# Two attention layers on one core: the order of TensorE's scans, fills and products rewritten

## What was changed

Both layers now take TensorE's order from a written series; before, only layer 1 did, and layer 0's was worked out by a formula. The number of scans, fills, products and turns of the maxima is the same. Layer 0's order was, with S a scan, F a fill, m the turn and [..] a burst: F S F [p4 p5] S F S m S F F [0 1] S F S F S F [2 3] S F.

```diff
-BURSTS = {1: [("prev", 4), ("prev", 5)], 5: [("own", 0), ("own", 1)], 8: [("own", 2), ("own", 3)]}
 SCAN, FILL, ROWS = "scan", "fill", "m"
-SERIES = [SCAN, FILL, FILL, ("prev", 10), ("prev", 11),
-          FILL, SCAN, FILL, ("prev", 12),
-          SCAN, FILL, SCAN, FILL, ("own", 0), ("own", 1),
-          FILL, SCAN, SCAN, FILL, FILL, ("own", 2), ("own", 3),
-          SCAN, ROWS, FILL, SCAN, FILL, ("own", 4), ("own", 5),
-          SCAN, FILL, FILL, SCAN, ("own", 6), ("own", 7),
-          FILL, SCAN, SCAN, FILL, FILL, ("own", 8), ("own", 9),
-          FILL, SCAN]
+SERIES = ([FILL, SCAN, FILL, SCAN, FILL, ("prev", 4), ("prev", 5),
+           SCAN, ROWS, SCAN, FILL, FILL, SCAN, ("own", 0), ("own", 1),
+           FILL, SCAN, SCAN, FILL, FILL, ("own", 2), ("own", 3),
+           FILL, SCAN],
+          [FILL, SCAN, ("prev", 10), ("prev", 11),
+           FILL, SCAN, SCAN, FILL, FILL, ("prev", 12),
+           SCAN, FILL, SCAN, FILL, ("own", 0), ("own", 1),
+           FILL, SCAN, SCAN, FILL, FILL, ("own", 2), ("own", 3),
+           ROWS, SCAN, FILL, SCAN, FILL, ("own", 4), ("own", 5),
+           FILL, SCAN, SCAN, FILL, FILL, ("own", 6), ("own", 7),
+           FILL, SCAN, FILL, SCAN, ("own", 8), ("own", 9),
+           FILL])
...
-        self.ORDER = []
-        if L0:
-            n = 0
-            for p, place in enumerate(self.PLACES):
-                upto = self.NS * (p + 1) // self.NP
-                self.ORDER += [("item", i) for i in range(n, upto)] + [place] + BURSTS.get(p, [])
-                n = upto
-        else:
-            scans, places = iter(range(self.NS)), iter(self.PLACES)
-            for x in SERIES:
-                self.ORDER.append(("item", next(scans)) if x == SCAN else next(places) if x in (FILL, ROWS) else x)
...
+        scans, places = iter(range(self.NS)), iter(self.PLACES)
+        self.ORDER = [("item", next(scans)) if x == SCAN else next(places) if x in (FILL, ROWS) else x for x in SERIES[layer]]
...
```

More of the change, by code:

```diff
@@ L525, in __init__ @@
         self.UNIT_OF = {h: u for u, hs in enumerate(self.UNITS) for h in hs}
-        self.ORDER = []
-        if L0:
-            n = 0
-            for p, place in enumerate(self.PLACES):
-                upto = self.NS * (p + 1) // self.NP
-                self.ORDER += [("item", i) for i in range(n, upto)] + [place] + BURSTS.get(p, [])
-                n = upto
-        else:
-            scans, places = iter(range(self.NS)), iter(self.PLACES)
-            for x in SERIES:
-                self.ORDER.append(("item", next(scans)) if x == SCAN else next(places) if x in (FILL, ROWS) else x)
-            assert [x for x in SERIES if x in (FILL, ROWS)].index(ROWS) == self.ROWS_AT
-            assert next(scans, None) is None and next(places, None) is None
+        scans, places = iter(range(self.NS)), iter(self.PLACES)
+        self.ORDER = [("item", next(scans)) if x == SCAN else next(places) if x in (FILL, ROWS) else x for x in SERIES[layer]]
+        assert [x for x in SERIES[layer] if x in (FILL, ROWS)].index(ROWS) == self.ROWS_AT
+        assert next(scans, None) is None and next(places, None) is None
         assert sorted(kb for what, kb in self.ORDER if what in ("prev", "own")) == list(range(self.NKB))
```

## The computation

```
# layer 0: keys are context and latents together, 1601 + 256
kmat, v = split((concat(ctx, x) @ kv_w + kv_b))
attn = softmax(where(mask, einsum(q, kmat) / 16, -inf))
x    = mlp(rmsnorm(einsum(attn, v) @ out_w + out_b + x)) + x
# layer 1: keys are the context, 1601
attn = softmax(einsum(q1, k1) / sqrt(8) + mask)
x    = layernorm(einsum(attn, v1) @ Wo + bo + x)
```

## Baseline

| what | value |
|---|---|
| median of 3 runs | 1862.61 us (1861.05 to 1865.82) |
| profiled execution, its own time | 1861.63 us |
| its span | 1859.9 us |
| TensorE (PE) busy | 1636.1 us, 88% |
| VectorE (DVE) busy | 1432.3 us, 77% |
| ScalarE (ACT) busy | 1266.4 us, 68% |
| exponentials, L1234 | 1050.4 us busy |
| row maxima, L1353 and L1357 | 825.6 and 350.7 us busy |
| products, L1139 | 559.1 us busy |
| scans, L1089; fills, L1127 and L1123 | 446.5; 419.1 and 126.6 us busy |

### Its profile

One profiled execution on the slowest core, in us unless ns is written; L12 is line 12 of the kernel. 1 busy time (PEld: TensorE's weight loads), 2 busy tenths in 40 slices (PEclk: granted clock), 3 DMA queues, 4 the chain that ended last, 5 costly groups with the idle time before them and its releaser, 6 DMA issues. The chain is left out here.

```text
span 1859.9 us, 39004 instructions
## 1 busy us (share of the span) xinstructions
PE 1636.1 (88%) x14676; PEld 696.9 (37%) x14676; DVE 1432.3 (77%) x1690; ACT 1266.4 (68%) x1864; POOL 246.1 (13%) x596
## 2 busy tenths in 40 slices
PE   6998579999968997499999999999999999999966
PEld 4666134444433442033333333333333333333326
DVE  4776556667635664789999999999999999999927
ACT  2343157667655673178888888888888888888870
POOL 3544301101111111200000000000000000000002
PEclk9999589999989999589999999999999999999998
DMA  6998755555512321212222222222222222221101
GB/s 182 284 291 232 187 110 116 108 108 112 115 55 72 122 88 34 49 29 42 41 41 41 41 41 41 41 42 40 40 39 39 40 40 41 42 42 40 31 22 47
DMA packets 227122, 147.27 MB, mean 79 GB/s; under 512 B 160021, under 2 KB 202133, under 8 KB 226918
## 3 DMA queue, kind: packets, MB, share of 16 engines
q1 hardware_dynamic: 219622, 127.05, 29.6%
q0 software_dynamic: 7296, 17.57, 3.2%
HBM read 103.72 MB, written 36.60 MB: 75 GB/s over the span
## 5 line engine op out<-in xcount | busy, mean ns | idle before, releaser
L1234 ACT ACTIVATE a_probs<-a_psum 128x1024 f32<-128x1024 f32 (+2 forms) x1376 | 1050.4, 806 | 228.3 <-PE a_psum L1127 108.0
L1353 DVE TENSOR_REDUCE a_m_two<-a_psum 128x1 f32<-128x1024 f32 (+1 forms) x768 | 825.6, 1109 | 182.5 <-PE a_psum L1089 178.5
L1139 PE MATMUL a_psum<-a_probs,a_values 128*32 128x256 f32 (+1 forms) x8192 | 559.1, 388 | 0.1
L1089 PE MATMUL a_psum<-a_keys,a_queries 48*128 48x512 bf16 (+2 forms) x2560 | 446.5, 339 | 95.2 <-DVE a_m_two L1353 34.8
L1127 PE MATMUL a_psum<-a_queries,a_keys 50*128 50x512 bf16 (+1 forms) x1664 | 419.1, 387 | 36.8 <-ACT a_probs L1234 34.1
L1357 DVE TENSOR_REDUCE a_m_two<-a_psum 128x2 f32<-128x1024 f32 (+1 forms) x320 | 350.7, 1113 | 5.5 <-PE a_psum L1089 2.6
L1139 PEld LDWEIGHTS a_psum<-a_probs,a_values 128*32 128x32 f32 (+1 forms) x8192 | 211.6, 109 | 235.5 <-issue 146.5
L1089 PEld LDWEIGHTS a_psum<-a_keys,a_queries 48*128 48x128 bf16 (+1 forms) x2560 | 128.3, 96 | 330.2 <-DVE a_m_two L1353 135.1
L1127 PEld LDWEIGHTS a_psum<-a_queries,a_keys 50*128 50x128 bf16 (+1 forms) x1664 | 108.8, 94 | 288.6 <-ACT a_probs L1234 213.9
L1123 PE MATMUL a_psum<-a_queries,a_keys 99*128 99x256 bf16 x768 | 126.6, 277 | 20.8 <-DMA a_queries<-mrows 14.1
L911 POOL COPY a_values<-a_values_in 128x104 f32<-128x104 f32 (+1 forms) x96 | 33.4, 347 | 810.1 <-PE a_psum L1139 791.8
(11 more groups left out here) (120 smaller groups left out, 933.0 us busy)
## 6 DMA issues: line engine op xcount, KB each, us to landing
a_keys<-kp SPq DMA_DIRECT2D x768, 26.0 KB
proj_hT<-in_ctxT SPq DMA_DIRECT2D x16, 800.5 KB, 9.1
mid_mask<-in_mask SPq DMA_DIRECT2D x16, 800.5 KB, 4.3
kp<-proj_pc_k SPq DMA_DIRECT2D x32, 288.0 KB, 4.5
a_keys<-kp SPq DMA_DIRECT2D x32, 288.0 KB
v<-proj_vals POOLq DMA_DIRECT2D x8, 768.0 KB, 4.9
a_keys<-kp SPq DMA_DIRECT2D x32, 192.0 KB
a_queries<-qp SPq DMA_DIRECT2D x32, 192.0 KB
```

The source lines that it names most:

```text
L1089: mm = nc.tensor.matmul(max_psum[:, n % 2, i, at:at + keys_n], queries[slot][r0:r1, j, qb * P:(qb + 1) * P], keys[slot][r0:r1, j % KH, k0: ...
L1139: mm = nc.tensor.matmul(out_psum[32 * j:32 * j + 32, :], values[G % 2][0:rows, fast.FIRST // P + kb, j % KH, :], probs_ring[0:rows, 2 * kb ...
L1234: nc.scalar.activation(probs_ring[0:rows, halves[0]:halves[-1] + 1, :], buf[0:rows, 0:len(halves), :], ACT.Exp).then_inc(probs_ready, 1)
L1353: ins = dve.tensor_reduce(m_two[:, G % 2, jq, at:at + 1], buf, AX.XY, ALU.max)
```

## Expected

Layer 0 was taken as bound by TensorE's in-order stream, layer 1 by VectorE. Savings of 10 us in layer 0 and 1 us in layer 1 gave 1862.6 - 10 - 1 = about 1852 us, range 1836 to 1870.

## Measured

Change in run time: -1.4%.

The changed kernel takes 1840.25 us (median of 4 runs, 1836.77 to 1842.25) against 1863.71 us (4 runs, 1861.05 to 1865.82): ratio 0.9864, 95% interval 0.9845 to 0.9884, 23 us less. It is faster, as forecast, and inside the range of 1836 to 1870 us, but the gain is twice the 11 us that were forecast.

The account below looks back on a forecast made before the run.

Parts of the forecast that it names:

- Layer 0 would gain 0.45 us per group: Layer 0, 32 head groups: spacing fills from the buffers they reuse saves about 0.45 us per group; 10 us counted in all.
- The stepping: Walking through each layer's new order with trace durations: layer 0 about 0.45 us less per group, layer 1 within 0.1 us.
- the allowance: Layer 0: part of the 0.45 us per group is lost to the maxima rows' transfers, leaving 0.3 us x 32 = 10 us.
- that chain of transfers: Layer 0: reload of the maxima rows, issued at 464.83, ahead of the first fill needing them at 466.49; claimed not shortened.
- The fill at 466.49: Layer 0: taken as the first fill that needs the maxima rows, whose reload was issued at 464.83.
- Layer 1 would stay within 0.1 us: Layer 1, 64 groups: two VectorE idles go, a short one appears and another grows; 0 to 2 us in favour overall.
- the second idle grows: Layer 1: VectorE's 0.26 us idle per group lengthens because the maxima turn goes ahead of the scan behind the burst.
- Layer 1 is bound by VectorE.: Layer 1: VectorE sets the pace, idling 0.44, 0.26 and 0.39 us per group behind bursts, with only two scan buffers.
- The way to the other side: Layer 0 keeps its period; layer 1 loses 64 x 0.16 = 10 us, ending at 1873 us; slower by over 0.3%: chance 0.17.

## Looking back

### Why the prediction was right about the direction and wrong about where and how much

The prediction was 11 us less, 10 of them from layer 0 and about 1 from layer 1. Measured were 23 us less, all from layer 1. That the direction came out as forecast is luck: the layer that was to give the gain gave none.

**The main cause.** The whole gain is layer 1's: with its order alone new the kernel took 1841.94 us, with both layers' 1840.25, against 1863.71 before. The mean group of layer 1 falls from 15.77 to 15.43 us. Within it, two stretches cost less. The first and larger saving is the turn of the maxima, one small matmul: it is put straight behind a burst of products and is hidden in the burst's end, and the stretch from that burst to the next falls from 2.23 to 2.01 us. The second comes with the short scan (the key ends, 0.69 us on VectorE where a long one takes 1.22), which now stands in front of the half-length burst of product 12 and not behind it: the stretch behind that burst falls from 1.79 to 1.68 us. Every kernel with the short scan there shows 1.68 and every kernel without it 1.77 to 1.79. What makes it shorter is not shown: the last scan of the stretch starts 1.27 us behind the burst's start before and 1.14 us after, and the profile puts the idle time in front of it down to "issue" before (0.39 us) and to VectorE after (0.34 us). The two come to 0.33 of the 0.34 us. The other five stretches only change places, 11.81 us before and 11.80 after.

This table has, for each kernel, the microseconds from the start of each burst of products to the next, in one undisturbed group of layer 1 (2 3 is the burst of key blocks 2 and 3). The new order consists of three pieces, and each was also run without the others. A, around 10 and 11: one of the two scans between the bursts of 8 9 and 10 11 moves behind the burst of 10 11, and the short scan in front of that of 12. B: the turn moves from behind the scan that follows the burst of 2 3 to ahead of it. C, from 4 to 9: one fill moves from behind the burst of 6 7 to ahead of it.

| behind burst | before | A | B | C | A, B | A, C | all |
|---|---|---|---|---|---|---|---|
| 2 3 | 2.23 | 2.23 | 2.01 | 2.23 | 2.01 | 2.23 | 2.01 |
| 4 5 | 1.97 | 1.98 | 2.19 | 2.83 | 2.20 | 2.84 | 2.83 |
| 6 7 | 2.85 | 2.84 | 2.85 | 1.97 | 2.84 | 1.97 | 1.98 |
| 8 9 | 2.40 | 1.81 | 2.40 | 2.85 | 1.84 | 1.77 | 1.76 |
| 10 11 | 1.76 | 2.39 | 1.76 | 1.78 | 2.40 | 2.39 | 2.40 |
| 12 | 1.79 | 1.68 | 1.79 | 1.77 | 1.68 | 1.68 | 1.68 |
| 0 1 | 2.83 | 2.83 | 2.83 | 2.83 | 2.83 | 2.83 | 2.83 |
| sum | 15.83 | 15.76 | 15.83 | 16.26 | 15.80 | 15.71 | 15.49 |

Read down column B: the turn saves 0.22 us behind 2 3, and the next stretch gives 0.22 back. There VectorE is behind, the last scan before the burst of 6 and 7 waits for it, and the burst waits behind the scan; what TensorE saves ahead of that point ended in this wait. The kernel with A and B shows the wait, the scan at 1309.56, right before its burst:

```profile
1309.55 0.10 PEld L1083 LDWEIGHTS a_psum<-a_keys,a_queries 48*128 48x128 bf16 x2 [0.54 <-DVE a_m_two L1351]
1309.56 0.39 PE L1083 MATMUL a_psum<-a_keys,a_queries 48*128 48x512 bf16 x2
...
1309.88 1.07 PE L1133 MATMUL a_psum<-a_probs,a_values 128*32 128x256 f32 x16
```

With piece C this stretch holds a fill, two scans and two fills, and takes 2.83 us, as it does behind 0 1 in every kernel of the table (2.40 where its first fill is of one half block only). In the kernel after, that time is a loop through ScalarE: burst at 1280.96, two-half fill at 1281.96, its exponential from 1282.39, the fill that reuses its buffer loaded at 1283.47 after the weight port had waited 0.52 us for ScalarE, next burst at 1283.79. A scan in between waits for VectorE too (0.27 us of the array, until 1282.83), but the fill behind it waits longer. So the 0.22 us pass through. Piece C alone, however, puts a scan right before the burst of 8 and 9 with two more behind it, the last of which keeps the array idle for 0.47 us until VectorE is done (2.85 instead of 2.40), and costs 26 us; piece A takes one of the two behind it away (1.76). Alone the pieces are worth -3, about +1 (within noise) and +26 us, all three together -23. The turn's saving shows only with C in place, and C pays only with A: with A and C and the turn in its old place the group takes 15.71 us, with all three 15.49.

**Layer 0 would gain 0.45 us per group, of which 0.3 would be left, 10 us.** The stepping was borne out and the allowance was wrong. With layer 0's copy-outs (the stores of a finished group's products) issued by GpSimd and no longer between the store of the maxima rows and their reload, a group measured 9.13 us in the new order and 9.60 in the old, and the kernel 1821.7 and 1836.7 us. As the change stood, none of it was left: 9.69 us before, 9.72 after. The failed step is "Part of it is lost ... that chain of transfers is not shortened. I count 0.3 us": 0.15 us was allowed for the chain, and it took all of the 0.5. (The fill at 466.49 that the prediction leaned on waited, by its row, for ScalarE and not for the rows.) TensorE's array waited 4.5 us in 8 places for those rows before and 13.6 us in 18 after. The other waits only changed sides: the weight port's wait for VectorE at the scans went from 44.5 us to 0.4, and its wait for ScalarE at the fills from 27.4 to 63.8 (43.5 with the copy-outs moved). The loads and stores of one group follow each other in SyncE's program (timeline of the kernel after, SyncE's issues: start us, us, engine, line, operation):

```profile
445.58 0.31 SPq L768 DMA_DIRECT2D mrows<-a_m_turned  x1
445.94 2.49 SPq L686 DMA_DIRECT2D attn_T<-a_out_T  x4
448.47 0.56 SPq L687 DMA_DIRECT2D den<-a_out_T  x1
449.07 0.41 SPq L774 DMA_DIRECT2D a_queries<-mrows  x1
```

3.5 us pass between the store's issue and the reload's, 3.1 of them with the issue of five copy-outs of another group. They stand in a loop from group to group: turn, copy, store, reload, first fill, next turn. It cost the old order 0.18 us per group (9.69 us, and 9.51 without the copy-outs in it) and the new one 0.71 (9.72 and 9.01), and the change left it as it was. The Trainium skill (DMA: Bandwidth & Descriptors, Issuing engines are not separate DMA queues) says that issuing from several engines saves only the sequencer's time, "which is usually small relative to the DMA itself". That it saves only issue time, this case bears out: the store of the rows took no less to land with the copy-outs moved (median 2.3 us, 1.9 before). But here the 3.1 us of issue were not small beside that, they lay in a loop between groups, and moving them took 18.5 us off the kernel, 1840.2 to 1821.7.

**Layer 1 would stay within 0.1 us, since the new waits of VectorE replace the old.** The prediction read one move the wrong way round: the new series takes a scan from in front of the burst of products 10 and 11 and puts it behind. The waits moved much as it said all the same (0.44 and 0.39 us gone, a short one of 0.25 behind products 10 and 11), with one of 0.41 behind 6 and 7 that was not foreseen. The failed step is "the second idle grows: the maxima turn now goes ahead of the scan behind the burst". It fell, from 0.26 to 0.22 us. The turn was charged a slot of 0.16 us in its new place, a figure for which no row stands, and delayed the scan by 0.03 us there; the 0.22 us that leaving its old place saved were not credited. In a kernel in which only the turn of layer 1's new order was put back (layer 0 had its old order and an earlier reload, and the layers are read apart), layer 1's 63 intervals took 985.3 us instead of 972.2: that is 13 of the 20 us that the forecast of layer 1 missed. The rest is mostly the stretch behind the burst of 12, 0.11 us per group, which the stepping did not find.

**"Layer 1 is bound by VectorE."** Too simple. VectorE's reads of back-to-back scans start 1.13 us apart, so that 12 long ones, the short one (0.67) and the last reduction of the maxima (0.08) need 14.3 us, and the group takes 15.49. Different stretches are bound by different engines, and it is a sum over stretches that has to be made. VectorE's idle time per group fell by 0.21 us while the group fell by 0.34.

**The way to the other side** (layer 0 held by the transfers, the scan behind the turn 0.16 us later, 1873 us) was half right: layer 0 was held at its old period. The scan came 0.03 us later, and layer 1 became faster.

### What to carry to other kernels

When an in-order engine alternates bursts with short feeding work, write down the time from burst to burst, stretch by stretch, with what each stretch waits for; what a piece of a reordering saves is kept only if no stretch behind it ends in a wait for another engine, and three pieces worth -3, +1 and +26 us alone were worth -23 together. Try a small, independent instruction straight behind the longest one and not between two short ones: here that made the stretch 0.22 us shorter. Before counting a gain in one engine's order, look for a loop that goes round through the transfers: one engine that issued store, unrelated copy-outs and reload in turn kept a gain of 15 us back.

### What the runs showed of the hardware that was not expected

A matmul of 128 rows and 16 weight columns started 0.89 us into a burst of sixteen that the profile shows as 1.07 us long, its weights loaded 0.67 us into it; the next matmul, of 48 rows, came 1.04 us after the burst's start, where it had been 1.01 without the small one. Issuing the reload of the maxima rows earlier, right behind its store, made the kernel 27 us slower (1867.6 against 1840.2 us). The issuing engine then waited 86.0 us in 29 places for the landing and issued the rest of the group without a pause behind it. The same kind of wait, 59.7 us in 29 places, did no such harm where the five copy-outs had been given to another engine (1821.7 us).
